# The output projection of an attention tile as four plain float32 products

### What does this kernel compute?

```python
diff = probs[:, :, 0] - lam * probs[:, :, 1]
attn = jnp.einsum('bhts,bhsd->bhtd', diff, v)
attn = attn * jax.lax.rsqrt(jnp.mean(attn * attn, axis=-1, keepdims=True) + EPS)
attn = attn * subln_weight
attn = attn.transpose(0, 2, 1, 3).reshape(b, t, e)
return attn @ wout.T
```

### What does the change do?

`heads_t` becomes one plain float32 tensor and `pe_product` multiplies it with the unsplit weights `wo_raw`: four float32 matmuls per tile in place of twelve float32r ones. VectorE's subtraction for the low part goes, and so do the split of the weights at the start (one copy on ScalarE, one subtraction on GpSimd) and the tensors that held it. Since `wo_raw` is now read to the end of the stage, the shared network's `z_buf`, which lay over it, gets a tensor of its own.

```diff
-        wo = [st.sbuf(f"wo_{part}", [P, KD, DIM], F32R) for part in ("hi", "lo")]
+        z_rows = st.sbuf("z_rows", [P, TT, DIM])
...
-        heads_t = [st.sbuf(f"heads_t_{part}", [P, KD, P], F32R) for part in ("hi", "lo")]
+        heads_t = st.sbuf("heads_t", [P, KD, P])
...
-        sh.z_buf = [wo_raw[:, t, :] for t in range(TT)]
+        sh.z_buf = [z_rows[:, t, :] for t in range(TT)]
...
         def pe_product(pe, b, jl):
             n, _, _ = tile(b, jl, OUT)
-            pe.wait_ge(weight_step, 3)
-            pe.wait_ge(at_lo_done, n + 1)
+            pe.wait_ge(weight_step, 2)
+            pe.wait_ge(at_read, n + 1)
             for e in range(KD):
-                last = split_product(nc, ps_m[:], (heads_t[0][:, e, :], heads_t[1][:, e, :]), (wo[0][:, e, :], wo[1][:, e, :]), e == 0, e == KD - 1)
+                last = nc.tensor.matmul(ps_m[:], heads_t[:, e, :], wo_raw[:, e, :], start=e == 0, stop=e == KD - 1)
             last.then_inc(y_done, 1)
...
                     act.wait_ge(weight_step, 1)
-                    nc.scalar.copy(wo[0][:], wo_raw[:]).then_inc(setup_act, 1)
                     nc.scalar.copy(gate[0][:], gate_raw[:]).then_inc(setup_act, 1)
...
-                    nc.scalar.copy(heads_t[0][:], ps_m[:].rearrange("p (h t) -> p h t", t=P)).then_inc(at_hi_done, 1)
+                    nc.scalar.copy(heads_t[:], ps_m[:].rearrange("p (h t) -> p h t", t=P)).then_inc(at_read, 1)
...
-                if piece == 1 and live(mode, jl, OUT):
-                    dve.wait_ge(at_hi_done, n + 1)
-                    nc.vector.tensor_tensor(heads_t[1][:], ps_m[:].rearrange("p (h t) -> p h t", t=P), heads_t[0][:].bitcast(F32), ALU.subtract).then_inc(at_lo_done, 1)
...
-                pool.wait_ge(setup_act, 3)
-                nc.gpsimd.tensor_tensor(wo[1][:], wo_raw[:], wo[0][:].bitcast(F32), ALU.subtract).then_inc(weight_step, 1)
+                pool.wait_ge(setup_act, 2)
                 nc.gpsimd.tensor_tensor(gate[1][:], gate_raw[:], gate[0][:].bitcast(F32), ALU.subtract).then_inc(weight_step, 1)
```

More of the change, by code:

```diff
@@ L554, in attend @@
         rms_step, normed_done = st.sem("rms_step"), st.sem("normed_done")
-        at_done, at_hi_done, at_lo_done = st.sem("at_done"), st.sem("at_hi_done"), st.sem("at_lo_done")
+        at_done, at_read = st.sem("at_done"), st.sem("at_read")
         x_loaded = [st.sem(f"x_loaded{i}") for i in range(2)]
```

### What did one profiled run look like?

One profiled execution on the slowest core, in us unless ns is written; L12 is line 12 of the kernel. 1 busy time (PEld: TensorE's weight loads), 2 busy tenths in 40 slices (PEclk: granted clock), 3 DMA queues, 4 the chain that ended last, 5 costly groups with the idle time before them and its releaser, 6 DMA issues. The chain is left out here.

```text
span 3505.0 us, 57494 instructions
## 1 busy us (share of the span) xinstructions
PE 3236.3 (92%) x17410; PEld 2586.9 (74%) x17410; DVE 2503.1 (71%) x3686; ACT 1951.7 (56%) x3427; POOL 1377.1 (39%) x2153
## 2 busy tenths in 40 slices
PE   8999995899999999999999997859999999999997
PEld 7888884577777777777777775648888888888876
DVE  6777775789999999999999896325555555555544
ACT  2222223777787777778778785214444444444434
POOL 0000000027676666666666666642222222222222
PEclk9999996999999999999999998989999999999999
DMA  6666665456656565656566565236777777777775
GB/s 251 224 224 229 224 225 164 121 146 162 165 153 172 146 175 145 173 151 167 161 157 166 154 167 160 100 97 191 202 207 206 210 218 217 212 211 208 213 245 204
DMA packets 339104, 641.55 MB, mean 183 GB/s; under 512 B 39008, under 2 KB 137888, under 8 KB 335024
## 3 DMA queue, kind: packets, MB, share of 16 engines
q1 hardware_dynamic: 301152, 574.51, 53.5%
q0 software_dynamic: 34112, 47.45, 7.4%
q10 hardware_dynamic: 3600, 16.78, 1.2%
HBM read 422.90 MB, written 215.94 MB: 182 GB/s over the span
## 5 line engine op out<-in xcount | busy, mean ns | idle before, releaser
L874 ACT ACTIVATE sh_plain_room<-att_ps_s,att_neg_max 128x1024 f32<-128x1024 f32 x512 | 570.3, 1115 | 149.4 <-DVE att_neg_max L986 133.7
L986 DVE TENSOR_REDUCE att_neg_max<-att_ps_s 128x1 f32<-128x1024 f32 x512 | 600.7, 1215 | 46.2 <-PE att_ps_s L759 44.8
L759 PE MATMUL att_ps_s<-sh_room 64*128 64x512 f32 x3072 | 435.0, 415 | 71.1 <-ACT sh_plain_room L874 36.5
L1074 POOL DMA_INDIRECT slots<-att_entry,att_slot x384 | 423.1, 1102 | 155.0 <-issue 99.9
L759 PEld LDWEIGHTS att_ps_s<-sh_room 64*128 64x128 f32 x3072 | 290.5, 189 | 176.4 <-issue 142.0
L928 DVE SCALAR_TENSOR_TENSOR sh_plain_room<-sh_plain_room,att_weight 128x1024 f32<-128x1024 f32 x256 | 346.6, 1354 | 9.1
L86 PE MATMUL exp_ps_ab<-sh_room 128*128 128x512 f32 x792 | 323.7, 409 | 13.8 <-DVE exp_z L220 6.5
L1597 POOL DMA_INDIRECT total<-exp_ye,exp_rows x64 | 106.9, 1671 | 560.6 <-ACT exp_ye L1466 447.6
L88 PE MATMUL exp_ps_ab<-sh_room 128*128 128x512 f32 x792 | 312.2, 394 | 0.0
L87 PE MATMUL exp_ps_ab<-sh_room 128*128 128x512 f32 x792 | 311.6, 393 | 0.0
L717 PE MATMUL att_ps_t<-att_ident,sh_plain_room 128*128 128x128 f32 x2048 | 289.7, 279 | 18.4 <-ACT sh_room L818 18.4
(11 more groups left out here) (281 smaller groups left out, 8153.9 us busy)
## 6 DMA issues: line engine op xcount, KB each, us to landing
sh_plain_room<-in_w_t SPq DMA_DIRECT2D x64, 1408.0 KB, 6.3
sh_room<-k_parts SPq DMA_DIRECT2D x260, 256.0 KB, 5.2
sh_room<-v_parts SPq DMA_DIRECT2D x64, 1024.0 KB
sh_room<-q_parts SPq DMA_DIRECT2D x260, 128.0 KB, 4.9
v_parts<-proj_v_out SPq DMA_DIRECT2D x64, 512.0 KB, 3.3
x_parts<-att_x_t SPq DMA_DIRECT2D x64, 512.0 KB, 2.9
sh_plain_room<-in_w_t SPq DMA_DIRECT2D x64, 512.0 KB, 4.2
sh_room<-x_parts SPq DMA_DIRECT2D x15, 2048.0 KB, 12.7
```

The costliest lines, as they stand in the source:

```text
L759: last = nc.tensor.matmul(ps_s[s][:, cols], q_buf[q % 2][rows, q_part, q_cols], k_buf[q % 2][rows, k_part, cols], start=m == 0, stop=m == 2)
L874: nc.scalar.activation(prob[s][i][:], ps_s[s][:], ACT.Exp, bias=neg_max[:, s, i : i + 1], accum_out=total).then_inc(exp_done[s], 1)
L986: nc.vector.tensor_reduce(neg_max[:, s, i : i + 1], ps_s[s][:], AX.X, ALU.max, negate=True).then_inc(max_done[s], 1)
L1074: nc.gpsimd.indirect_dma_start(slots, bass.IndirectOffsetOnAxis(ap=slot[four][:, c : c + 1], axis=0), entry[four][:, c, :], None, bounds_c ...
```

### How long did it take before?

| | before |
|---|---|
| time, median of 3 executions | 3506.54 us (3500.36 to 3518.15) |
| span of the profiled execution | 3505.0 us |
| mean granted TensorE clock of the span | 0.978 |
| PE busy | 3236.3 us (92%) |
| PEld (weight loads) busy | 2586.9 us (74%) |
| DVE busy | 2503.1 us (71%) |
| ACT busy | 1951.7 us (56%) |
| POOL busy | 1377.1 us (39%) |

### What did the forecast say?

TensorE was taken to bound the attention stage: per tile 3.7 - 2.84 - 0.69, about +0.15 us, over 64 tiles +10 us, less perhaps 2 us once for the weights' split, giving 3514 us, range 3480 to 3570 us.

### Did it help?

The edit hardly moved the run time (+0.48%).

| | before | after |
|---|---|---|
| time, median | 3507.45 us (3500.36 to 3518.15, 4 runs) | 3523.65 us (3517.60 to 3527.00, 4 runs) |
| ratio, 95% interval | | 1.0048 [1.0027, 1.0070] |
| span of the profiled execution (its own time after: 3526.11 us) | 3505.0 us | 3524.4 us |

A forecast was written before the change was run, and what follows sets the result against it.

The forecast's parts named there:

- its wait for the low part is worth its length, 0.69 us: Attention stage, ahead of the projection: TensorE's wait for the heads' low part goes, about 0.69 us a tile.
- The plain product takes 3.7 us, sixteen passes of 0.23 us: Output projection: four plain float32 matmuls take the upper bound, 3.7 us a tile, in place of twelve matmuls' 2.84 us.
- A tile grows by 0.15 us, 10 us in all: Attention tile on TensorE: 3.7 - 2.84 - 0.69, about +0.15 us, over 64 tiles +10 us.
- VectorE loses 0.69 us of work a tile and wins nothing by it: Attention stage: VectorE's saved 0.69 us is handed back waiting for TensorE's next turning, unless TensorE is also earlier.
- The split of the weights, which is no longer made at the start, gives 2 us once: Kernel start: the vanished split of the weights gives back perhaps 2 us once.
- weight loads that add two passes to each product: Projection: exposed weight loads add 1.84 us a tile, 118 us in all, time about 3632 us; chance of slower 0.38.
- a product of fewer passes: Projection: fewer passes let VectorE's 0.69 us a tile count, 44 us, time near 3462 us; chance of faster 0.2.

### Why was the prediction right, and what its reason missed?

The forecast was 3514 us, within half a per cent of before; 3523.65 us were measured, inside the range of 3480 to 3570 us and 0.48% above before. That the forecast held is luck. It expected a longer product to make every tile a little longer; the tiles became a little shorter, and a loss at another place, which it did not know of, brought the time up.

- **The main cause of the measured 16 us** is the place of TensorE's loop in its code, which no term of the forecast dealt with. TensorE runs the attention stage as a loop over batches, and the change shortens its program ahead of this loop by 16 instructions. At each of the six jumps back to the loop's start TensorE then goes on only after two fetches of code in a row in place of one: 30.1 us of idle time there in place of 10.5, and a clock fallen to 1.2 GHz behind it. The six batches with such a jump at their end take 1213.1 us in place of 1188.9. With 16 idle instructions put ahead of the loop the changed kernel took 3501.33 us, level with the kernel before (ratio 0.9994 [0.9976, 1.0011]); with 240 put into the old kernel, so that its loop starts at the place of the changed one modulo 256, the old kernel's idle time rose from 1.6 to 1.9 us at each jump to 4.3 to 5.4 us, close to the 4.5 to 5.3 us of the changed one.
- **TensorE sets the time of a tile (128 tokens, one projection), and its wait for the low part is worth its length, 0.69 us:** right. With the subtraction taken out and the twelve matmuls kept, a tile fell by 0.73 us and the kernel to 3459.64 us, 45 us below the kernel before.
- **The plain product takes 3.7 us, sixteen passes of 0.23 us:** this upper bound was the right choice, its size a little off. The product took 3.51 us, 0.67 more than the twelve matmuls' 2.84 and not 0.86. The trace shows it as eight matmuls; sixteen passes would be 0.22 us each, which fits but is not seen. With the subtraction kept and waited for, the plain product made a tile 0.67 us longer and the kernel took 3543.26 us, 39 us above the kernel before.
- **A tile grows by 0.15 us, 10 us in all:** this step failed. The wait gave back 0.72 us and the product cost 0.67, which leaves -0.05 us, and the tile went from 24.27 to 24.22 us. Over 64 tiles this is 3 us, too little for the times to show: with the loops of all engines written out, so that nothing jumps back, changed and old kernel took 3490.02 and 3491.89 us.
- **VectorE loses 0.69 us of work a tile and wins nothing by it, as it waits for TensorE:** as forecast. Its idle time rose from 1.59 to 2.23 us a tile, 0.41 us of it at its wait for the block that TensorE turns behind the projection (0.73 to 1.14 us; medians).
- **The split of the weights, which is no longer made at the start, gives 2 us once:** not seen apart; the first batch took 192.6 us in place of 193.3.
- **The rivals:** weight loads that add two passes to each product (118 us in all) did not come about, as 3.51 us a tile show; neither did a product of fewer passes, with which VectorE's 44 us would have counted.

The 19.4 us between the two profiled spans are 23.9 us from the first to the last scores, some 4 us around them and -8.1 us in the experts, whose code the change leaves alone. The twelve other profiles of these experiments have 1135 to 1147 us from the first expert turning to the end, and both kernels (1146.0 and 1137.9 us) lie in that spread.

### What carries over to other kernels?

When a change alters the number of instructions of an engine with a loop, look at the back edges before believing the time: an idle time there that no semaphore explains, with code fetches in the DMA records, can be larger than the change itself (here 19.6 us beside 3), and a few idle instructions ahead of the loop, or writing the loop out, separate the two. A product of fewer instructions isn't always a cheaper one (here 3.51 us in place of 2.84): count what one plain product takes, and weigh it against the wait it removes. Filling an engine's wait with later work can win nothing where another engine's chain is next in line: two such orders left the time at 3507.03 and 3508.76 us.

### What did the hardware show that was not expected?

- One fetch of 16,384 bytes of code takes 0.9 to 2.0 us in the attention stage, before and after (medians 1.13 and 1.19). A jump of TensorE back to its loop's start idles it 1.6 to 2.0 us where it goes on after one fetch, and 4.3 to 5.4 us where it goes on after two. The Trainium skill, "Advanced Engine Details and Errata", section ISA Cache, gives lines of 16 KB, 256 instructions; the fetches of this trace have that size, and shifts by 16 and by 240 instructions act as that period has it. The Trainium skill, "Runtime: NRT & Kernel Launch", section Instruction fetch mechanics, states that a taken branch whose target isn't at hand forces a fetch before execution goes on; the trace agrees, with TensorE going on 1.89 us after such a fetch has landed. Which instructions lie in which piece was not read, so it is only inferred that the start of the loop, as the change places it, needs two pieces.
- The granted clock fell from 2.4 to 1.2 GHz at all six idle times of TensorE of 4.5 to 5.3 us in the changed kernel, and at none of the six of 1.6 to 1.9 us before. The length of the idle time alone does not decide: with 16 idle instructions ahead of the loop it fell behind 1.89 and 1.96 us but not behind 1.92, and with TensorE's loop written out in the changed kernel it fell behind idle times of 0.69 to 0.92 us. What else it takes, these runs don't show.
- A plain float32 product of 128x128 by 128x512 runs as two matmuls, 0.43 us apart; eight make the 3.51 us of a tile. The Trainium skill, "FP8 and Floating Point Precision", section TensorE Precision Notes, gives four passes for true float32; the trace is consistent with that: 3.51 us over sixteen are 0.22 us each, beside 0.23 us for one float32r matmul of the same size.
- An operation of GpSimd on 128x1 took 0.57 us where it began ahead of VectorE's 1.28 us operation and 1.55 us where it began during it (medians of 32 tiles: 572 and 1554 ns). That the one delays the other is the reading that fits; no run isolated it, and GpSimd's spans are rough.
